# GNN block on one core: no drain of GpSimd, and ScalarE writes b_2 into the bank of a node step's second products

**Profiler page.** How to read it: one execution, slowest core, us unless ns; L and a number is a source line. 1 busy time by engine, 2 the same in 40 slices (tenths; PEclk the granted TensorE clock), 3 DMA queues, 4 the chain that set the end, 5 groups by cost and what they waited for, 6 DMA issues and landing times.

```text
span 1345.3 us, 27468 instructions
## 1 busy us (share of the span) xinstructions
PE 1297.1 (96%) x9282; PEld 1085.1 (81%) x9282; DVE 1077.1 (80%) x2108; ACT 892.7 (66%) x1815; POOL 950.9 (71%) x992
## 2 busy tenths in 40 slices
PE   6899999999999999899999999999999999999994
PEld 5677777877787787699988998888888888888883
DVE  5777777777777777677787776999999998888884
ACT  3466666666666665566656666777777777777773
POOL 6777777777777770776677661777777777777774
PEclk9899999999999999899999999999999999999997
DMA  5344544444554542577777775767766632333331
GB/s 156 74 112 112 114 111 104 112 112 106 107 123 96 115 109 64 142 191 188 181 189 196 187 187 136 187 182 177 181 178 168 180 110 83 99 102 103 102 95 56
DMA packets 298677, 179.18 MB, mean 133 GB/s; under 512 B 233393, under 2 KB 237819, under 8 KB 298517
## 3 DMA queue, kind: packets, MB, share of 16 engines
q1 hardware_dynamic: 265717, 144.78, 41.0%
q0 software_dynamic: 31424, 30.95, 11.2%
q10 hardware_dynamic: 1396, 1.68, 0.4%
HBM read 120.32 MB, written 60.01 MB: 134 GB/s over the span
## 4 chain that ended last, share of the span: by engine, by line
PE 55%; POOL 28%; issue 10%; DVE 2%; DMA 2%; POOLq 1%; SPq 1%; ACT 1%; ACTq 0%; DVEq 0%
POOL er L642 15%; POOL out_rows L731 13%; PE psF L784 9%; PE psE L784 8%; PE psM L777 4%; PE psM L784 4%; PE psG L784 4%; PE psG L835 4%; PE psF L801 3%; PE psF L777 3%; PE psG L777 2%; PE psE L935 1%; PE psM L871 1%; PE psM L860 1%; PE psM L935 1%
## 5 line engine op out<-in xcount | busy, mean ns | idle before, releaser
L642 POOL DMA_INDIRECT er<-in_x,edges x376 | 362.6, 964 | 114.6 <-issue 114.3
L642 POOL DMA_INDIRECT er<-x_rows,rows x196 | 188.8, 963 | 110.8 <-issue 54.8
L642 POOL DMA_INDIRECT er<-h_rows,rows x196 | 188.3, 960 | 87.9 <-issue 58.8
L731 POOL DMA_INDIRECT out_rows<-held,edges x196 | 193.3, 986 | 69.5 <-issue 69.2
L1488 DVE TENSOR_TENSOR_SCAN psM<-same,psM 64x512 f32<-64x512 f32 x98 | 125.1, 1276 | 10.1 <-DMA inv<-inv_line 4.8
L784 PE MATMUL psM<-bd_c,held 128*128 128x128 f32 x784 | 125.0, 275 | 0.1
L784 PE MATMUL psF<-bd_u,f_U 128*128 128x128 f32 x632 | 122.4, 275 | 0.6 <-ACT f_U L1067 0.6
L784 PE MATMUL psF<-bd_c,f_xT 128*128 128x128 f32 x632 | 122.2, 275 | 0.0
L784 PEld LDWEIGHTS psM<-bd_c,held 128*128 128x128 f32 x784 | 107.1, 192 | 8.1 <-issue 4.1
L1427 DVE TENSOR_REDUCE n_var<-held 128x8 f32<-128x512 f32 x98 | 66.8, 682 | 54.4 <-ACT held L1071 54.0
L1075 ACT ACTIVATE f_std<-f_var,eps_c 128x8 f32<-128x8 f32 x196 | 58.1, 296 | 68.9 <-DVE f_var L1427 68.3
(11 more groups left out here) (241 smaller groups left out, 3626.0 us busy)
## 6 DMA issues: line engine op xcount, KB each, us to landing
xd<-in_x SPq DMA_DIRECT2D x98, 256.0 KB
out_rows<-g_out SPq DMA_DIRECT2D x98, 256.0 KB, 2.5
held<-src_line SPq DMA_DIRECT2D x49, 256.0 KB, 3.4
x_rows<-held SPq DMA_DIRECT2D x98, 128.0 KB
same<-same_line SPq DMA_DIRECT2D x98, 128.0 KB
inv<-inv_line SPq DMA_DIRECT2D x98, 128.0 KB
h_rows<-late SPq DMA_DIRECT2D x98, 128.0 KB, 2.6
same<-same_line SPq DMA_DIRECT2D x49, 130.0 KB
```

What stands on the lines that cost most here:

```text
L642: pool.indirect_dma_start(into, None, table, bass.IndirectOffsetOnAxis(index, 0)).then_inc(s, 16)
L731: pool.indirect_dma_start(out, bass.IndirectOffsetOnAxis(edges[:, SIDX, t:t + 1], 0), held[:, t * H:(t + 1) * H], None, bounds_check=bound ...
```

**Starting point.**

| what | value |
|---|---|
| median of 3 runs (lowest, highest) | 1346.84 us (1345.39, 1348.05) |
| the profiled execution, its time | 1347.01 us |
| the profiled execution, its span | 1345.3 us |
| PE (TensorE) busy | 1297.1 us, 96% |
| DVE (VectorE) busy | 1077.1 us, 80% |
| ACT (ScalarE) busy | 892.7 us, 66% |
| POOL (GpSimd) busy | 950.9 us, 71% |
| granted TensorE clock, mean | 0.99 of full speed |

**Reference program.**

```python
N, E, H = 100000, 25000, 64            # dst is sorted: dst = N * u**2, u uniform
# layer 0
msg = relu(concat([x[dst], x[src], edge_attr]) @ W_m1 + b_m1) @ W_m2 + b_m2
agg = segment_sum(msg, dst, N)
upd = relu(concat([x, agg]) @ W_u1 + b_u1) @ W_u2 + b_u2
x = ln(x + (ln(x + upd) * gamma + beta))
# layer 1: sage(h) = h @ W_s + (segment_sum(h[src], dst, N) / deg) @ W_n + b
h = relu(sage(x, W_self1, W_neigh1, b1))
out = ln(x + sage(h, W_self2, W_neigh2, b2))
```

**Change tried.** The drains of GpSimd at three of its waits and at the end of the block are left out. In a node step, ScalarE writes b_2 (float32, repeated for the eight rows of a partition, in the new tile `bias_rows8`) into the layer-1 bank right after it has read the bank in its relu; TensorE's bias matmul for that bank is left out, and the second products are added to what the bank holds. The bias matmul of the edge chunks (`t_o`) stays.

```diff
--- before.py
+++ after.py
@@ -167,7 +167,8 @@
         brest = sb("brest", [96, H])
         bpart = sb("bpart", [96, H], BF16)
         bmid = sb("bmid", [96, H], BF16)
-        bias3 = sb("bias3", [96, BANK], BF16)
+        bias3 = sb("bias3", [96, TC * H], BF16)
+        bias_rows8 = sb("bias_rows8", [P, DW])
         pick = sb("pick", [96, P], BF16)
 
         edges = sb("edges", [P, 4, NT], I32)
@@ -282,8 +283,8 @@
             sem, "f_xT_ps f_xT_sb f_u_ps f_U_sb f_r_ps f_sq1 f_var1 f_std1 f_rstd1".split())
         f_y_sb, f_yT_ps, f_yg_sb, f_sT_sb, f_sc_ps, f_sq2, f_var2, f_std2, f_rstd2, f_x1_sb = map(
             sem, "f_y_sb f_yT_ps f_yg_sb f_sT_sb f_sc_ps f_sq2 f_var2 f_std2 f_rstd2 f_x1_sb".split())
-        g_xT_ps, g_xT_sb, g_h_ps, g_h_sb, g_o_ps, g_r_sb, g_sq_sb, g_var_sb, g_std_sb, g_rstd_sb, g_out_sb = map(
-            sem, "g_xT_ps g_xT_sb g_h_ps g_h_sb g_o_ps g_r_sb g_sq_sb g_var_sb g_std_sb g_rstd_sb g_out_sb".split())
+        g_xT_ps, g_xT_sb, g_h_ps, g_h_read, g_h_sb, g_o_ps, g_r_sb, g_sq_sb, g_var_sb, g_std_sb, g_rstd_sb, g_out_sb = map(
+            sem, "g_xT_ps g_xT_sb g_h_ps g_h_read g_h_sb g_o_ps g_r_sb g_sq_sb g_var_sb g_std_sb g_rstd_sb g_out_sb".split())
         out_stored = sems("out_stored", 2)
 
         er_in, ea_in, line_in, src_in = sems("er_in", RING), sems("ea_in", 3), sems("line_in", 3), sems("src_in", 3)
@@ -353,7 +354,8 @@
         def lines_there(k):
             return line_in[k % 3], through(k, 3, (16, 32, 32))
 
-        block = ctx.enter_context(nc.Block())
+
+        block = ctx.enter_context(nc.Block(no_gpsimd_drain=True))
 
         @block.sync
         def _(sp):
@@ -688,8 +690,6 @@
                     wait(pool, m_T_ps, count(t // TC - RING))
                 x_rows(t, er_in[t // TC % RING])
 
-
-            pool.drain()
             pool.wait_ge(rows_found, 1)
             landed(x1_stored, 32, 2)
             for c in range(NCH):
@@ -716,11 +715,9 @@
 
             pool.wait_ge(stored_by_ready, 1)
             for c in range(NCH):
-                if c == NCH - 1:
-                    pool.drain()
-                elif c >= FINE:
+                if FINE <= c < NCH - 1:
                     dense_landed(c)
-                elif c % 4 == 0:
+                elif c < FINE and c % 4 == 0:
                     dense_landed(c + 3)
                 pool.wait_ge(t_out_sb, count(c))
                 for t in range(c * TC, (c + 1) * TC):
@@ -838,7 +835,7 @@
                 if s == 0:
                     pe.wait_ge(edge_w_sb, W_READY)
                 pe.wait_ge(g_h_sb, count(s))
-                mm(bank_g(s)[:, :], pick[:, :], bias3[:, :], start=True, stop=False, skip_group_check=True)
+
                 rows_out(bank_g(s), [(g_h[:, s % 2], bd_s2[:, :])], g_o_ps, begin=False)
 
             def m_in(c):
@@ -929,7 +926,7 @@
                 pe.wait_ge(t_x1_in[c % RING], count(c, 16, RING))
                 wait(pe, t_out_sb, count(c - 2))
                 ps = bank_t(c)[:, 0:TC * H]
-                mm(ps, pick[:, :], bias3[:, 0:TC * H], start=True, stop=False, skip_group_check=True)
+                mm(ps, pick[:, :], bias3[:, :], start=True, stop=False, skip_group_check=True)
                 mm(ps, ident[:, :], t_x1[:, c % RING], start=False, stop=False, skip_group_check=True)
                 for k in range(TC):
                     last = mm(ps[:, k * H:(k + 1) * H], t_T[:, c % 2, k * P:(k + 1) * P], w_l2[:, :], start=False,
@@ -1110,7 +1107,13 @@
 
             def g_relu(s):
                 wait(act, g_o_ps, count(s - 2))
-                relu(g_h[:, s % 2], bank_g(s)[:, :], b1_c, g_h_ps, g_h_sb, s)
+                act.wait_ge(g_h_ps, count(s))
+                A(g_h[:, s % 2], bank_g(s)[:, :], ACT.Relu, bias=b1_c).then_inc(g_h_read, 1)
+                if s == 0:
+                    act.wait_ge(edge_w_sb, W_READY)
+
+                act.wait_ge(g_h_read, count(s))
+                A(bank_g(s)[:, :], bias_rows8[:, :], ACT.Copy).then_inc(g_h_sb, 1)
 
             def g_sq_(s):
                 wait(act, g_var_sb, count(s - 2))
@@ -1368,13 +1371,14 @@
             def bias_rows():
 
                 after(V.tensor_copy(brow[:, :], cen[0:96, CB2]))
+                V.tensor_copy(tiles(bias_rows8[:, :]), cen[:, CB2].unsqueeze(1).to_broadcast([P, 8, H]))
                 after(V.tensor_copy(bpart[:, :], brow[:, :]))
                 after(V.tensor_tensor(brest[:, :], brow[:, :], bpart[:, :], ALU.subtract))
                 after(V.tensor_copy(bmid[:, :], brest[:, :]))
                 after(V.tensor_copy(bpart[32:64, :], bmid[32:64, :]))
                 after(V.tensor_tensor(brest[:, :], brest[:, :], bmid[:, :], ALU.subtract))
                 after(V.tensor_copy(bpart[64:96, :], brest[64:96, :]))
-                for t in range(8):
+                for t in range(TC):
                     last = V.tensor_copy(bias3[:, t * H:(t + 1) * H], bpart[:, :])
                 last.then_inc(edge_w_sb, 1)
```

**Estimate beforehand.** TensorE was to pace the kernel from about 560 to 830 us, GpSimd from 832.93 us. Gains 5.0 + 0.3 + 8.0 + 0.2 = 13.5 us, so 1346.84 to 1333.3 us, range 1328 to 1340.

**After the run.** Change in run time: -0.5%.

The changed kernel takes 1340.47 us (median of 5 runs, 1338.64 to 1341.67) against 1346.84 us (5 runs, 1344.93 to 1348.23): a ratio of 0.995, 95% interval 0.9938 to 0.9963. It is 6.4 us faster, where 13.5 were forecast.

The account below looks back on a forecast made before the run.

Parts of the forecast that it names:

- The end: GpSimd's drain before the last chunk removed: scatter 193 follows 8.95 us earlier, some loads return (about 0.9 us); gain 8.0 us.
- the block's own drain: GpSimd's drain at the end of the block: leaving it out was priced at a gain of 0.2 us.
- the second products could start at 682.58: just in time: Second-stage node step: ScalarE's copy of about 0.6 us follows its relu (681.87), bank ready at about 682.5, so TensorE keeps pace.
- 0.2 us of each of the 25 node steps: Second edge stage, paced by TensorE: leaving out the bias matmul gains 0.2 us per node step, 5.0 us in all.
- the end of the message stage: Stage paced by GpSimd: only one node step's saving on TensorE counts, a gain of 0.3 us.
- the 5.3 us forecast for the matmul: TensorE's bias matmul left out: GpSimd's chain of h-row gathers was to start 5.3 us earlier.
- the term that was put at nothing: ScalarE's copy of about 0.6 us per node step was to be in time and cost TensorE nothing.
- `f_U`, which ScalarE writes after b_2, is in time: Second-stage node step: f_U comes about 0.55 us later, at 683.2; its products are due near 683.5, so that holds.
- the later node steps pay nothing at the end: After the second stage, TensorE's savings only bring dense stores forward, so that the last scatters don't wait for them.
- The two drains in the middle: GpSimd's other drains stand in waits for stores; no gain was counted for leaving them out.

**Why the prediction was right in its direction and twice too high.**

The kernel became faster by 6.4 us (1346.84 to 1340.47), not by 13.5 (1333.3; the range from 1328 to 1340 just misses it).

**What made it faster is that GpSimd no longer drains ahead of the last four scatters.** The drain stood as a hole of 9.25 us in GpSimd's row, 7.30 of them before GpSimd even loaded the values it was to wait for. With the drains alone left out and TensorE's bias matmul kept, the kernel took 1340.9 us, 0.9956 of before (0.994 to 0.9972). With the drains kept and only the write of b_2 moved to ScalarE it took 1350.67 us, 1.0032 of before (1.0017 to 1.0046), and the hole was there to the hundredth, though the last dense rows had been stored long before.

**The end: right, a little under-sized.** The forecast took 8.0 us for the hole and thought that some loads of values would come back into it. They did not: scatters 192 to 196 start in 5.15 us where they took 14.91, 9.76 less. In the profiled execution the gathers and scatters ahead of them took 1.4 us more (495.97 us from the first gather to scatter 192, 494.58 before), and the span ended 0.4 us sooner after the last scatter's start (2.47 us for 2.89). That is where the block's own drain stood, priced at 0.2 us: the same 2.89 us stand in both profiles that keep the drains and 2.46 to 2.48 in the six that don't. So 9.8 + 0.4 us stood where the forecast had 8.0 + 0.2.

**The step that failed: "the second products could start at 682.58: just in time", and so "0.2 us of each of the 25 node steps", 5.0 us, on the path.** The matmul was worth the 0.22 us: with ScalarE's write left out altogether the step fell from 11.27 to 11.05 us, and the kernel took 1335.69 us, 4.8 less than the changed one. The write was as long as assumed (0.60 us) and began 0.03 us after the relu. But the margin of 0.08 us (ready at 682.5, due at 682.58) left out two things that the rows show: the engine that waits starts 0.05 us after the write's end, and what waits is not the product but its weight load, which stands 0.11 us ahead of it. So the load came 0.10 us late in every steady step of that stage, and the step kept 11.14 us. Nor is every step steady: at one place in the middle of the stage TensorE waited 0.41 and 0.61 us for the write, and two steps took 30.04 us where they took 29.53 before and 29.50 without the write. From the first steady step to the last store of h rows the matmul's removal was worth 4.3 us (253.4 to 249.2), and 2.1 were left of it with the write (251.3): it took back 1.5 in the steady steps and 0.5 in the middle. The first 42 us of the stage add to that in the profiles (the whole stage: 295.6 us with the matmul, 293.8 on average with the write, 289.6 with neither), but there five profiles with the write differ by 2.5 us among themselves, so what the write costs in those 42 us is not shown.

**What the forecast had not looked for, 1: the end of the message stage.** It had a gain of 0.3 us there. GpSimd sets the pace up to its last gather of messages, but behind that gather the work is a chain of short steps through ScalarE, and there ScalarE's write stands in front of other work: in the changed kernel the write of 0.60 us at 530.83 us came just before the two squares of the last chunk, which start 1.25 us after the relu where they started 0.57 us after it. With the write (five profiles) the last x rows were stored 32.0 to 32.7 us after that gather, without it (three profiles) 31.2 to 31.4: about 1.0 us lost. Another 1.3 us of the difference between the two first profiles comes earlier: their last gathers of messages start at 503.94 and 505.23 us. That can't be put down to the change. Up to the 17th gather alone the profiles differ by 1.9 us (27.8 to 29.8 us, without the one whose waits delayed its start), and from there to the last gather all eight take 475.8 to 477.8 us in no order by what was changed.

**What it had not looked for, 2: TensorE's own code.** GpSimd may gather h rows once all 32 parts of the last store have landed. In the changed kernel 31 landed by 832.93 us and the last at 834.93, while a packet of 16 KB of TensorE's instructions was loaded from 832.78 to 833.71. Before the change the nearest packet ended 2.8 us ahead of the store's issue, and the gather followed the issue in 2.41 us, now in 4.43. Each node step has one matmul less (74 packets in that queue in place of 75), so the places in the program where the next packet is fetched have moved against the work. Moving them once more, by 128 waits that were already met (64 instructions), brought it back to 2.44 and 2.46 us (two kernels); the changed kernel once more had 4.09. In all eight profiles the packet beside the store and the late part go together, at the last store of h rows (four with, four without) and at the last store of x rows (three with, five without): 1.2 to 2.0 us. This is a mechanism shown in the traces; a gain in time from avoiding it was not, since the kernel with the moved packets took 1340.84 us (ratio to before 0.9944 to 0.9972) and the changed one beside it 1339.51 (0.9926 to 0.996). The Trainium skill, Runtime: NRT & Kernel Launch, Instruction fetch mechanics, says that code comes in blocks of 16 KiB over a DMA queue of the sequencer and that crossing a block costs little, mostly hidden; the traces agree on the size. What the rows show beside it is a cost for another engine's transfer, up to 2.0 us. The Trainium skill, DMA: Bandwidth & Descriptors, Queues, rings and completion order, has each DMA engine taking turns between its queues packet by packet, which fits one late part of 32; that the packet shared its engine with that part is not shown, as the trace doesn't name the engine.

Together, ahead of GpSimd's first gather of h rows: the forecast had -0.3 and -5.0; the profiles have about +1.0 (end of the message stage), -1.8 on average and -2.1 in the changed kernel's (second stage) and +1.3 to +2.0 (the late part). So TensorE's part bought nothing on the path, and with the later gathers of messages the first gather of h rows came at 835.19 us, 2.26 later than before. The times agree: with the drains gone and TensorE's matmul kept 1340.9 us, with ScalarE's write in its place 1340.47, with neither 1335.69 us; with the drains kept, the same exchange made the kernel 4.1 us slower. So about the 5.3 us forecast for the matmul are there in the time (5.2), and the term that was put at nothing, ScalarE's write, cost 4.8. The rows place 3.1 of these, 1.0 at the end of the message stage and 2.1 in the second stage; the rest isn't placed.

**Right: `f_U`, which ScalarE writes after b_2, is in time** (in the step read above it ends at 684.55 us, the load of its products begins at 684.70). **Right too: the later node steps pay nothing at the end.** They did get shorter (10.52 to 10.30, 6.82 to 6.60 in seven of eight), the last dense store was issued at 1326.08 us in place of 1333.48, and the last scatter started at 1336.30, behind the scatters ahead of it and not behind a dense row.

**Still open.** The two parts alone measure -5.7 and +4.1 us, which sums to -1.6, but together they measured -6.4. One reading is that, with the drains alone gone, the dense rows, whose last store was issued at 1333.48 us, end too late for the full 9.8 us, and that the shorter node steps then buy back what they lose earlier. It is only argued: in the one profile where only the drains were left out, which is of that kernel's slowest execution, the last scatters waited for nothing but each other. Another reading is the pace of GpSimd's gathers of h rows. From the first to the last of their 196 starts the kernel before took 246.75 us, with 9 of the steps between them over 1.3 us; the six profiles without TensorE's bias matmul took 248.5 to 249.8 with 18 to 20 such steps, and the one where only the drains were left out 253.50, also with 20. If either change by itself brings this loss of 2 us or more, the sum of the two counts it twice, which would be some 2 of the 4.7 us. The kernel before has one profile only, so that isn't shown either, nor what makes those gathers slower. The two drains in the middle cost nothing that can be seen: GpSimd waits for stores there anyway, and with them or without them its first gather of h rows follows the last store's issue by 2.41 us, and its first gather of x rows follows the last store of x rows by 2.93 and 2.95 us with them and, where no packet ran beside that store, 2.90 to 2.93 without.

**What to carry to other kernels.**

Moving 0.22 us of work from a full engine to one with a third of its time idle is a gain only where the new work is done before the weight load of the product that needs it; take the margin to the load (here 0.11 us ahead of the product), less the hand-over (here 0.05 us), and also look at the stretches where the work is a chain of short steps, since there an engine at 66% has nothing to spare. A drain of GpSimd behind a row of indirect transfers cost 9.8 us in all and showed as idle time with the releaser "issue", which names no event that was waited for; two drains at waits for stores cost nothing that could be seen. Before crediting such a hole to transfers, look at whether a drain stands in it. Where a stage ends on the last part of a store, look in the DMA records for a code packet beside it; both edits here that changed the number of TensorE's instructions (one matmul less in a node step, 64 waits more) moved those packets.

**What the runs showed of the hardware that was not expected.**

- A drain of GpSimd, put after its indirect scatters, took 7.30 us from the end of the last scatter to its next instruction, the same in two kernels (1328.49 to 1335.79 us and 1332.97 to 1340.27 us).
- One 16 KB packet of TensorE's instructions, 0.93 to 1.5 us long, beside a chunk's two stores of 128 KB: one of their 32 parts landed 1.2 to 2.0 us after the other 31, in seven of seven cases; in the nine cases with no such packet beside the stores no part was late.
- A product's weight load begins 0.11 us ahead of it in a dense stream, and it began 0.05 us after the end of the ScalarE write that it waited for. A bf16 matmul of 512 columns shows 0.38 us and takes 0.22 us of the stream.
